# Low halves of the late expert weights: two of four parts computed in slot 8 of their own half, not in slots 1 and 2 of the next

## The diff under test

Parts 2 and 3 of a chunk are made behind slot 8 of the chunk's own half, for halves 0 to 6, and the calls behind slots 1 and 2 of the next half are gone.

```diff
-    "pool": {"c": 4, "rsqrt": 4, "bias": 5, "x": 7, "late": {6: (0, 1)}, "behind": {1: 2, 2: 3}, "lo": (0, 1, 2, 3, 5, 7, 9)},
+    "pool": {"c": 4, "rsqrt": 4, "bias": 5, "x": 7, "late": {6: (0, 1), 8: (2, 3)}, "lo": (0, 1, 2, 3, 5, 7, 9)},
...
                     if i < NG - 1:
                         for q in at["late"].get(n, ()):
                             late_lo(gi, q)
-                    if i and n in at["behind"]:
-                        late_lo(gi - 1, at["behind"][n])
                     for job in (extra or {}).get((par, n), ()):
                         job()
```

## The computation

```python
x = x + tanh(g_xattn[0]) * xattn0(layernorm(x), ctx)
x = x + tanh(g_ffn[0]) * bitlinear_ffn(layernorm(x))
x = x + tanh(g_xattn[1]) * xattn1(layernorm(x), ctx)
x = x + tanh(g_ffn[1]) * experts(layernorm(x))
# xattn: softmax(q k^T / 4) v, then an output projection
# experts: W1[e] (1024 x 256), gelu, W2[e] (256 x 1024), two of eight per row
```

## Where the time went without the edit

| | before |
|---|---|
| median of three runs | 1175.44 us |
| profiled execution | 1169.18 us |
| its span | 1167.3 us |
| PE busy | 1005.6 us (86%) |
| DVE busy | 869.0 us (74%) |
| POOL busy | 664.7 us (57%) |
| ACT busy | 602.5 us (52%) |
| POOL L1935, residuals of the scores | 112 of 1208 ns |
| granted clock, mean of the profiled execution | 0.955 |

### Profiler output for the unedited kernel

One profiled execution on the slowest core, in us unless ns is written; L12 is line 12 of the kernel. 1 busy time (PEld: TensorE's weight loads), 2 busy tenths in 40 slices (PEclk: granted clock), 3 DMA queues, 4 the chain that ended last, 5 costly groups with the idle time before them and its releaser, 6 DMA issues.

```text
span 1167.3 us, 28450 instructions
## 1 busy us (share of the span) xinstructions
PE 1005.6 (86%) x9367; PEld 731.6 (63%) x9428; DVE 869.0 (74%) x1938; ACT 602.5 (52%) x1133; POOL 664.7 (57%) x614
## 2 busy tenths in 40 slices
PE   6777888778888887888887546999999999999997
PEld 3344555444455544555555445888888888888886
DVE  6777889779999987878876865566666666666664
ACT  2666565667999966776665431223233232232331
POOL 2676777857778736777778002345445444454454
PEclk9999999999999999999999655999999999999999
DMA  9011111104111110112211692223223232222321
GB/s 310 21 37 37 37 37 37 60 37 142 55 55 54 37 43 1 38 55 71 94 56 37 220 289 64 34 44 50 37 50 45 40 55 41 50 47 44 47 40 19
DMA packets 55965, 75.00 MB, mean 64 GB/s; under 512 B 11154, under 2 KB 44308, under 8 KB 55764
## 3 DMA queue, kind: packets, MB, share of 16 engines
q1 hardware_dynamic: 40724, 54.53, 14.3%
q0 software_dynamic: 15168, 19.50, 10.3%
HBM read 48.70 MB, written 27.13 MB: 65 GB/s over the span
## 4 chain that ended last, share of the span: by engine, by line
PE 52%; DVE 24%; ACT 10%; issue 6%; POOL 6%; DMA 1%; another core or an unknown queue 0%; POOLq 0%; SPq 0%; ACTq 0%; DVEq 0%
PE ps L911 18%; PE ps L925 17%; DVE WE L1327 6%; DVE area L1401 4%; POOL area L1935 2%; PE ps L622 2%; ACT WE L1114 2%; ACT WE L1108 2%; ACT WE L1097 2%; DVE WE L1306 2%; PE ps L899 2%; PE ps L548 2%; PE ps L603 1%; DVE WE L1342 1%; PE ps L605 1%
## 5 line engine op out<-in xcount | busy, mean ns | idle before, releaser
L1192 ACT ACTIVATE X<-ps,b1t 128x256 f32<-128x256 f32 x312 | 130.7, 470 | 328.7 <-PE ps L911 328.7
L2072 POOL DMA_INDIRECT out<-area x78 | 124.7, 1599 | 206.8 <-issue 187.9
L911 PE MATMUL ps<-area,WE 128*128 128x256 f16 x1872 | 215.6, 275 | 5.2 <-DVE area L1788 3.4
L925 PE MATMUL ps<-WE,X 128*128 x1872 | 210.6, 273 | 0.0
L911 PEld LDWEIGHTS ps<-area,WE 128*128 x1872 | 183.0, 99 | 34.5 <-issue 10.6
L925 PEld LDWEIGHTS ps<-WE,X 128*128 128x128 f16 x1872 | 181.5, 98 | 20.4
L1935 POOL TENSOR_TENSOR area<-WE,area 128x512 f16<-128x512 f32 (+1 forms) x112 | 135.3, 1208 | 77.0 <-ACT WE L995 77.0
L992 ACT ACTIVATE area<-ps 128x512 f16<-128x512 f32 (+1 forms) x160 | 96.6, 604 | 103.2 <-remote 65.5
L2064 POOL DMA_INDIRECT area<-rows,area x82 | 83.5, 1019 | 89.0 <-DVE area L1777 55.2
L1327 DVE TENSOR_REDUCE WE<-ps 128x8 bf16<-128x616 f32 x128 | 101.2, 794 | 37.2 <-PE ps L548 37.1
L1807 DVE TENSOR_TENSOR X<-X 128x512 f16<-128x512 f32 x156 | 108.0, 692 | 5.4
(11 more groups left out here) (239 smaller groups left out, 1936.9 us busy)
## 6 DMA issues: line engine op xcount, KB each, us to landing
area<-ew SPq DMA_DIRECT2D x24, 512.0 KB, 3.9
WE<-late SPq DMA_DIRECT2D x16, 512.0 KB, 7.2
WE<-ew SPq DMA_DIRECT2D x8, 512.0 KB, 4.7
late<-WE SPq DMA_DIRECT2D x8, 512.0 KB, 3.0
late<-area SPq DMA_DIRECT2D x8, 512.0 KB, 2.8
out<-X SPq DMA_DIRECT2D x8, 512.0 KB, 4.3
rows<-area SPq DMA_DIRECT2D x8, 512.0 KB, 4.2
X<-x SPq DMA_DIRECT2D x3, 1024.0 KB, 10.9
```

The source lines that it names most:

```text
L911: last = T.matmul(ps[:, H1 + q, (m % 2) * ST:(m % 2 + 1) * ST], lw, xsT[:, par, w, c, :], start=n == 0, stop=n == 5)
L925: last = T.matmul(ps[:, YB2[s_], 0:D], hid[:, par, w, m * ST + s_ * P:m * ST + (s_ + 1) * P], rw, start=n == 0, stop=n == 3 * MC - 1)
L1192: last = A.activation(gel[:, q, v * ST:(v + 1) * ST], ps[:, 1 + q, v * ST:(v + 1) * ST], ACT.Gelu, bias=b1t[:, bass.ds(e * MC + 2 * q + v, ...
L2072: G.indirect_dma_start(out, bass.IndirectOffsetOnAxis(ap=scatter_now[:, par, s_:s_ + 1], axis=0), yb[:, par, s_, :], None, bounds_check=B ...
```

## Forecast, written ahead of the run

No engine was taken as full in attention's sixteen halves; a chain of releases among PE, ACT, DVE and POOL bounds them. New place +12 us less 6 us relief gave +6 on 1175.4, so 1181 us, range 1169 to 1190.

## Measured

The kernel now needs 0.53% more time.

The changed kernel took 1180.01 us (median of 13 runs, 1175.01 to 1186.45), the kernel before 1174.48 us (13 runs). The ratio is 1.0053 with a 95% interval of 1.0032 to 1.0074: about 6 us slower, inside 1%. Its profiled execution took 1185.24 us, near the upper end of its runs, while that of before took 1169.18 us, the lowest of its own. So the two profiled executions differ by 16 us where the medians differ by 6, and I compare their traces half by half and not by their spans.

What follows compares the result with a forecast made beforehand.

Steps and rivals of the forecast that it cites:

- The cost of the new place: End of halves 0 to 5, both layers: slot 9's residual 1.3 us later, 0.2 to 0.3 absorbed; 12 x 1.0 = +12 us.
- The relief at the old place: Behind slot 1, halves 1 to 4 of each layer: one low part leaves the chain, 8 x 0.65 = 5 us gained.
- halves 5 and 6: Later halves of each layer: removing the low parts from the old place gains perhaps 1 us more.
- The last halves of a layer: Half 7 gives back 1.3 us, but half 6, with POOL also on the chain, takes the same 1.3 us.
- The rival: End of half: PE absorbs slot 9's late residual, relief counts for both parts in 12 halves; 8 us gained, 1167 us.
- The gate of TensorE's clock should not matter: In attention: the clock was granted 1.00 in most of it and the work is the same, so no effect.

## Review

### Why the prediction was right

The main cause: the two low parts stand on POOL ahead of the residual of a half's last slot (slot 9), and PE waits for that residual. This costs 0.92 to 0.94 us in nine of the twelve halves in which POOL also makes the low half of the next rows (x_lo); the other three hold a fall of the clock, so 11.2 us for all twelve is an estimate. With the same two parts one place later, behind that residual, the kernel took 1169.72 us, 10 us less than after the change.

- The forecast was 1181 us from +12 us and -6 us; measured were 1180.01 us and +0.53% (0.32% to 0.74%), so the median lay 1 us from the forecast.
- The cost of the new place: forecast 12 x 1.0 us, being 1.3 us of work less 0.2 to 0.3 us that PE absorbs. Rows at full clock give 0.92 to 0.94 us. The residual ended 1.25 us later after x_lo and about 0.3 us of that was absorbed. The place, the size and what absorbs it were as forecast.
- The relief at the old place: forecast 8 x 0.65 us in halves 1 to 4, where POOL also masks keys, and 1 us in halves 5 and 6. The forecast counted eight halves though it had found the low part on the chain of waits in five; the trace has it in six, the sixth being half 1 of layer 1. Between the kernel before and the one with the parts behind slot 9, seven of the eight halves differ by 0.24 to 0.93 us, 4.8 us together (one of the seven has a fall of the clock in both kernels). In the eighth the clock fell in one of them only. Halves 5 differ by 0.20 and -0.01 us and halves 6 by nothing up to their slot 4, so there the forecast was too high.
- The last halves of a layer: from slot 4 of half 6 to slot 4 of half 7 of layer 1 it took 25.65 us before and 24.62 us with the parts behind slot 9, 1.03 us less, where 1.3 us were forecast for half 7. In half 6 of layer 1 the parts are on the chain of the changed kernel with 1.27 us, as forecast.
- Added up over both layers, the rows give 11.2 us for the new place, 5.0 us of relief, and 2.5 less 2.1 us for halves 6 and 7, so +6.7 us, an estimate from the parts that could be compared. The forecast had 12, 6 and 0. Two of its terms were about 1 us too high, in opposite directions, and that the sum met the median within 1 us is to this extent luck.
- The times differ from these rows at one point. The kernel with the parts behind slot 9 is 3.6 us faster than before (0.31%, 0.15% to 0.48%), where the rows give 7 us, and 10 us faster than the changed one, where they give 13.7 us. So it seems to have a loss of its own of 3 to 4 us, and its trace shows one: the last halves of layer 0, from slot 4 to slot 4, took 32.67 us against 29.81 us before. That this loss is in all its runs is not shown. The kernel with the parts of chunks 2 to 6 shrunk to one column has no such stretch (29.06 us) and fits: it is also 0.31% (0.11% to 0.50%) or 3.6 us faster than before, and the rows give 5.0 + 2.1 us of relief less 3.7 us for the four halves in which it still pays for the new place, 3.4 us.
- The rival, that PE absorbs the late residual and the kernel gains 8 us, fell: PE's waits for these residuals grew from 8.2 to 20.7 us.
- The step that missed: "The gate of TensorE's clock should not matter". It matters somewhat. The end of half 1 of layer 0, by windows (start and end us, length, busy us of PE, PEld, DVE, ACT and POOL, granted clock, DMA share, GB/s), in the kernel after:

```profile
84.00:88.00 4.00, 1.83 (x28) 1.60 (x27) 4.00 (x4) 0.91 (x3) 3.33 (x3) 1.00 0.01 2
88.00:92.00 4.00, 3.83 (x31) 2.53 (x30) 2.01 (x3) 0.57 (x1) 1.61 (x2) 0.57 0.75 238
```

  and in the kernel before:

```profile
83.00:87.00 4.00, 1.57 (x26) 1.37 (x25) 4.00 (x4) 0.67 (x2) 3.24 (x2) 1.00 0.01 2
87.00:91.00 4.00, 3.95 (x45) 2.53 (x45) 3.05 (x9) 1.98 (x4) 0.32 (x1) 1.00 0.00 0
```

  Here the clock fell to 0.57 after the change and stayed at 1.00 before. It fell there in the profiled execution of all three kernels that have these parts at full size behind slot 8 at this point (the changed one, the one with four parts, and the one with the parts of chunks 2 to 6 shrunk) and in neither of those with them behind slot 7 or 9. What set it off is open: the PE wait just before it was 2.17 us, no longer than with the parts behind slot 9 (2.17 us) or before (2.43 us), where no fall followed. The half behind it took 31.65 us, 1.58 us more than with the parts behind slot 9, in place of 0.93 us: the fall cost 0.65 us. With all four parts behind slot 8, PE's waits of 2.17 us came with falls at nine of twelve places, and where one fell into a half the loss of that half doubled, from 1.5 to 3.2 us.

  In the +6 us the clock has a small part. The mean granted clock was 0.9511 in 30 runs of the changed kernel and 0.9518 in 25 of the kernel before. Within each kernel 0.001 of it goes with about 0.9 us, so this makes about 0.6 us, an estimate. At a mean of 0.954 the changed kernel took 1177.5 us and the one before 1171.1 us (middle of seven and of four runs); 2 of these 6.4 us come from the runs of the kernel before being those beside the experiments, with a median of 1172.51 and not 1174.48 us.

### What to carry to other kernels

Ask of a small filler job on a helper engine what stands directly behind it in that engine's order and who waits for that, not whether the engine has idle time in the stretch: 1.3 us of work was free behind the last residual in the halves compared at full clock and cost 0.93 us one place ahead of it. Of the places tried, the best was the one just behind the last job that the bottleneck waits for, in front of a wait for another engine. An idle gap was no free place where another engine on the chain worked beside it in an instruction that slowed (four scalings of VectorE, 2.23 us in place of 1.53 us, with the two parts ahead of x_lo), and a wait that is made longer on TensorE can cost a second time through its clock (at nine of twelve waits of 2.17 us).

### What the runs showed of the hardware

- POOL and DVE instructions took longer beside each other. DVE's residual L1401 (both inputs in SBUF) took 0.68 us in one place and 2.12 us beside POOL's x_lo; DVE's four scalings L1306 took 2.23 us in place of 1.53 us beside two POOL parts; POOL's 104-row residual took 1.61 us where it started beside the end of L1401 and 1.14 to 1.16 us where another POOL job came first. The Trainium skill, "GPSIMD Engine Reference", section "1. Specifications", says that GpSimd's SBUF interfaces are shared with VectorE and that contention arises with DVE instructions with two SBUF inputs or in a two-port mode. By that rule L1401, with its two SBUF inputs, would be stretched beside x_lo, and the trace agrees with 2.12 us against 0.68 us.
- A POOL subtraction of 128 x 1 took 0.18 us at its shortest, one of 128 x 256 0.67 us. Started beside DVE's L1401, the one of 128 x 1 took 0.64 us, so 0.46 us of that was not its own work.
- With all four parts behind slot 8, waits of TensorE of 2.17 to 2.19 us came with a fall of the granted clock (0.57 over four us) at nine of twelve places, and at the other three, all in layer 1, with none.
